# Softmax denominators from a column of ones, the second feed-forward product in f16 halves, and the last stage with the table stationary

## The diff under test

Three edits in one. First, V gets a seventeenth column of ones per head, written once; the product with V then yields the softmax denominators in PSUM, so ScalarE's exponential no longer accumulates them, and VectorE takes their reciprocal from PSUM. Second, ScalarE writes the relu of each hidden tile into one of four float32 buffers, and GpSimd makes an f16 high half and an f16 rest of it; w2 is split likewise once, after scaling by its largest magnitude, and each float32 matmul of the second product becomes three f16 matmuls; VectorE multiplies the result by one gain when it adds it. GpSimd's window copies for the next strip move to the middle of the splits. Third, in the last stage the table (32 columns) is stationary and the loaded data moves, 512 columns at a time, into 32 PSUM partitions per matmul; ScalarE copies the result, TensorE transposes it in four blocks, and VectorE adds one 128x512 block per job instead of four of 128x128. Its PSUM buffers go from eight to three pairs.

```diff
+            pe.wait_ge(mx_ready, 1)
+            pe.transpose(ps[1][0:2, 0, :], mx[:], ident[:]).then_inc(w2t, 1)
+            pe.wait_ge(mx_ready, 2)
+            pe.matmul(ps[2][:, 0, 0:2], ones[:], mdiag[:], start=True, stop=True).then_inc(w2t, 1)
...
+            v.wait_ge(w2_s, 16)
+            ch.then(v.tensor_reduce(mx[:, 0:1], w1_in[:].rearrange("p k q -> p (k q)"), AX.X, ALU.max,
+                                    apply_absolute_value=True))
+            v.tensor_reduce(mx[:, 1:2], w2_in[:].rearrange("p k f -> p (k f)"), AX.X, ALU.max,
+                            apply_absolute_value=True).then_inc(mx_ready, 1)
...
             for n in range(4):
-                v.tensor_copy(tok["w2T"][:, 4 * n:4 * n + 4, :], ps[4 + n][:]).then_inc(done, 1)
+                at = slice(4 * n, 4 * n + 4)
+                ch.link(v.tensor_scalar(tok["w2hi"][:, at, :], ps[4 + n][:], gain[:, 1, 1:2], None, ALU.mult))
+                v.scalar_tensor_tensor(out=tok["w2lo"][:, at, :], in0=ps[4 + n][:], scalar=gain[:, 1, 1:2],
+                                       in1=tok["w2hi"][:, at, :], op0=ALU.mult, op1=ALU.subtract).then_inc(done, 1)
...
-        V = sb("st_V", [HALF, 2 * 2 * NPAIR, P])
+        V = sb("st_V", [HALF, 2 * 2 * NPAIR, HEADS, HC + 1])
-        den = [sb(f"st_den{s}", [P, HEADS]) for s in range(2)]
...
-        h = sb("st_h", [P, FT, STOK])
+        cell, one_cell, pool_cell = sb("st_cell", [P, 1]), sb("st_one", [P, 1]), sb("st_pcell", [P, 1])
+        hr = [sb(f"st_hr{n}", [P, STOK]) for n in range(4)]
+        hhi, hlo = sb("st_hhi", [P, FT, STOK], F16), sb("st_hlo", [P, FT, STOK], F16)
...
-                        mm = pe.matmul(psO[64 * q:64 * q + 64, HC * g:HC * g + HC],
+                        mm = pe.matmul(psO[64 * q:64 * q + 64, (HC + 1) * g:(HC + 1) * (g + 1)],
                                        PT[s][:, 2 * j + hf, 64 * q:64 * q + 64],
-                                       V[:, 2 * (2 * r + q) + hf, HC * g:HC * g + HC],
+                                       V[:, 2 * (2 * r + q) + hf, g, :],
                                        start=(hf == 0), stop=(hf == 1))
...
-            pe.wait_ge(S[("relu_even", "relu_odd")[f % 2]], 8 * k + f // 2 + 1)
+            pe.wait_ge(S["h_split"], 2 * (FT * k + f + 1))
             for r in range(NPAIR):
-                mm = pe.matmul(psF[:, r * P:(r + 1) * P], h[:, f, r * P:(r + 1) * P], tok["w2T"][:, f, :],
-                               start=(f == 0 and r == 0), stop=(f == FT - 1), skip_group_check=True)
+                cols = slice(r * P, (r + 1) * P)
+                for n, (hp, wp) in enumerate(((hhi, "w2hi"), (hhi, "w2lo"), (hlo, "w2hi"))):
+                    mm = pe.matmul(psF[:, cols], hp[:, f, cols], tok[wp][:, f, :], start=(f == 0 and r == 0 and n == 0),
+                                   stop=(f == FT - 1 and n == 2), skip_group_check=True)
...
         def act_exp(act, i, u):
-            r, s = u // 2, u % 2
+            s = u % 2
             act.wait_ge(S["scores_read"], 8 * i + u + 1)
             wait(act, "turned_dve", 8 * i + u - 1)
-            if s == 0:
-
-                wait(act, "out_read", 4 * i + r - 1)
             for j in range(4):
 
-                ins = act.activation(Pr[s][:, j, :], Sm[s][:, j, :], ACT.Exp, scale=-1.0, bias=nmax[s][:, j:j + 1],
-                                     accum_out=den[r % 2][:, 4 * s + j:4 * s + j + 1])
+                ins = act.activation(Pr[s][:, j, :], Sm[s][:, j, :], ACT.Exp, scale=-1.0, bias=nmax[s][:, j:j + 1])
             ins.then_inc(S["probs_ready"], 1)
...
-            if u == 0 and n == 0:
-                wait(act, "ffn_done", k)
-            act.activation(h[:, 2 * u + n, :], psH[:], ACT.Relu).then_inc(S[("relu_even", "relu_odd")[n]], 1)
+            wait(act, "h_split", 2 * (FT * k + 2 * u + n - 3))
+            act.activation(hr[(2 * u + n) % 4][:], psH[:], ACT.Relu).then_inc(S[("relu_even", "relu_odd")[n]], 1)
...
         def dve_out(v, ch, i, r):
-            ch.link(v.reciprocal(rden[:], den[r % 2][:]))
+            po = psO[:, 0:HEADS * (HC + 1)].rearrange("p (g c) -> p g c", c=HC + 1)
             v.wait_ge(S["pv_done"], 8 * i + 2 * r + 2)
-            v.tensor_tensor(at[:].rearrange("p (g c) -> p g c", c=HC), psO[:, 0:P].rearrange("p (g c) -> p g c", c=HC),
+            ch.link(v.reciprocal(rden[:], po[:, :, HC]))
+            v.tensor_tensor(at[:].rearrange("p (g c) -> p g c", c=HC), po[:, :, 0:HC],
                             rden[:].unsqueeze(2).to_broadcast([P, HEADS, HC]), ALU.mult).then_inc(S["out_read"], 1)
...
-            v.tensor_tensor(flat(y), psF[:], flat(x1b), ALU.add).then_inc(S["ffn_read"], 1)
+            v.scalar_tensor_tensor(out=flat(y), in0=psF[:], scalar=tok["fgain"][:, 0:1], in1=flat(x1b),
+                                   op0=ALU.mult, op1=ALU.add).then_inc(S["ffn_read"], 1)
...
-            if att:
-                pool_windows(pool, i)
...
+            if ffn:
+                pool_split(pool, i - 2, 0, FT // 2)
+            if more:
+                pool_windows(pool, i + 1)
+            if ffn:
+                pool_split(pool, i - 2, FT // 2, FT)
+
+        def pool_split(pool, k, a, z):
+            if a == 0:
+                wait(pool, "ffn_done", k)
+            for f in range(a, z):
+                pool.wait_ge(S[("relu_even", "relu_odd")[f % 2]], 8 * k + f // 2 + 1)
+                pool.tensor_tensor(pool_cell[:], one_cell[:], one_cell[:], ALU.mult)
+                pool.tensor_copy(hhi[:, f, :], hr[f % 4][:]).then_inc(S["h_split"], 1)
+                pool.wait_ge(S["h_split"], 2 * (FT * k + f) + 1)
+                pool.tensor_tensor(hlo[:, f, :], hr[f % 4][:], hhi[:, f, :], ALU.subtract).then_inc(S["h_split"], 1)
...
-        SUB, NBUF, NBANK = 4, 6, 8
+        SUB, NBUF, NBANK = 4, 6, 3
...
-        ps = [ctx.enter_context(nc.psum_tensor(f"iv_ps{n}", [P, B * SUB * NBIN], F32)) for n in range(NBANK)]
+        rowmaj = [ctx.enter_context(nc.sbuf_tensor(f"iv_r{n}", [P, B * P], F32)) for n in range(NBANK)]
+        psR = [ctx.enter_context(nc.psum_tensor(f"iv_psR{n}", [P, B * P], F32)) for n in range(NBANK)]
+        psC = [ctx.enter_context(nc.psum_tensor(f"iv_psC{n}", [P, B * P], F32)) for n in range(NBANK)]
...
+            def turn(n):
+                pe.wait_ge(copied, n + 1)
+                if n >= NBANK:
+                    pe.wait_ge(added, n - NBANK + 1)
+                for b in range(B):
+                    mm = pe.transpose(psC[n % NBANK][:, P * b:P * b + P], rowmaj[n % NBANK][:, P * b:P * b + P], ident[:])
+                mm.then_inc(turned, 1)
+
             pe.wait_ge(f2_in, 16)
             for n, (g, c, q) in enumerate(jobs):
                 pe.wait_ge(y_in[n % NBUF], 16 * (n // NBUF + 1))
                 if n >= NBANK:
-                    pe.wait_ge(added, n - NBANK + 1)
-                for b in range(B):
-                    for s in range(SUB):
-                        at = NBIN * (SUB * b + s)
-                        mm = pe.matmul(ps[n % NBANK][:, at:at + NBIN], yt[n % NBUF][0:rows[g], s, P * b:P * b + P],
-                                       f2[0:rows[g], g, 2 * (SUB * c + s) + q, :], start=(b == 0 and s == 0), stop=False,
-                                       skip_group_check=True)
+                    pe.wait_ge(copied, n - NBANK + 1)
+                for s in range(SUB):
+                    mm = pe.matmul(psR[n % NBANK][NBIN * s:NBIN * s + NBIN], f2[0:rows[g], g, 2 * (SUB * c + s) + q, :],
+                                   yt[n % NBUF][0:rows[g], s, :], start=True, stop=True)
                 mm.then_inc(done, 1)
+                if n:
+                    turn(n - 1)
+            turn(len(jobs) - 1)
+
+        @block.scalar
+        def _(act):
+            for n in range(len(jobs)):
+                act.wait_ge(done, n + 1)
+                if n >= NBANK:
+                    act.wait_ge(turned, n - NBANK + 1)
+                act.copy(rowmaj[n % NBANK][:], psR[n % NBANK][:]).then_inc(copied, 1)
 
         @block.vector
         def _(v):
@@ -1818,12 +1890,10 @@
                     v.wait_ge(t_in[0], 16 * B * STRIPS // 2)
                 if g == 0 and c == 0 and q == 0:
                     v.wait_ge(t_in[1], 16 * B * STRIPS // 2)
-                v.wait_ge(done, n + 1)
-                for b in range(B):
-                    part = view[:, q, b, NBIN * (1 - g):NBIN * (2 - g), SUB * c:SUB * c + SUB]
-                    ins = v.tensor_tensor(part, ps[n % NBANK][:, SUB * NBIN * b:SUB * NBIN * (b + 1)]
-                                          .rearrange("e (n a) -> e a n", n=SUB), part, ALU.add)
-                ins.then_inc(added, 1)
+                v.wait_ge(turned, n + 1)
+                part = view[:, q, :, NBIN * (1 - g):NBIN * (2 - g), SUB * c:SUB * c + SUB]
+                v.tensor_tensor(part, psC[n % NBANK][:].rearrange("e (b n a) -> e b a n", b=B, n=SUB), part, ALU.add)\
+                    .then_inc(added, 1)
```

(59 more changed lines are left out.)

## The computation

```python
scores = (qg * kp).sum(axis=2)
attn = jax.nn.softmax(scores, axis=-1)
out = jnp.einsum('bghwn,bgchwn->bgchw', attn, vp)
...
q = _quantum_ffn(x1, phi_ffn)
h = jax.nn.relu(jnp.einsum('bsq,fq->bsf', q, w1) + b1)
ffn = jnp.einsum('bsf,ef->bse', h, w2) + b2
return _layernorm(x1 + ffn, gamma2, beta2)
...
U_plus = jnp.fft.irfft(Vf[None, :, :, None] * Uf_p[:, :, None, :], n=n, axis=1)[:, :sl]
out = jnp.einsum('btkd,k,kde->bte', U_plus, s, Mpp)
```

## Where the time went without the edit

| What | Before |
| --- | --- |
| median of three runs | 4804.03 us |
| the profiled execution, its own time | 4814.52 us |
| its span | 4812.8 us |
| PE / PEld / DVE / ACT / POOL busy over the span | 81% / 62% / 63% / 48% / 9% |
| stretch 1000 to 2000 us (strips): PE / DVE / ACT / POOL busy | 885.31 / 705.13 / 506.43 / 84.12 us |
| the same stretch: granted TensorE clock | 0.86 |
| stretch 4500 to 4813 us: PE / DVE busy | 263.54 / 58.32 us |
| the same stretch: granted clock, DMA share, GB/s | 0.58, 0.53, 152 |
| first issue of the last stage (L1772) | 4561.76 us |

### One profiled run, no edit

One profiled execution on the slowest core, in us unless ns is written; L12 is line 12 of the kernel. 1 busy time (PEld: TensorE's weight loads), 2 busy tenths in 40 slices (PEclk: granted clock), 3 DMA queues, 4 the chain that ended last, 5 costly groups with the idle time before them and its releaser, 6 DMA issues. The chain is left out here.

```text
span 4812.8 us, 149078 instructions
## 1 busy us (share of the span) xinstructions
PE 3879.7 (81%) x60937; PEld 3000.9 (62%) x60937; DVE 3017.3 (63%) x9964; ACT 2326.4 (48%) x5096; POOL 437.5 (9%) x644
## 2 busy tenths in 40 slices
PE   0798888888888889888885224699999799897798
PEld 0566666666766667666664212477777577665598
DVE  4366676776776777777674443477777677665511
ACT  0345545454454554554541112477777577665500
POOL 1000100101001010010001000111111111111000
PEclk9678898897898888888886557799999999998855
DMA  7100000000000000000002347433333433434364
GB/s 274 32 14 16 18 16 19 20 16 18 16 22 18 16 20 20 16 18 16 21 7 86 57 105 219 89 75 75 75 74 73 89 75 72 82 79 89 84 193 141
DMA packets 262344, 296.58 MB, mean 62 GB/s; under 512 B 129917, under 2 KB 196109, under 8 KB 256325
## 3 DMA queue, kind: packets, MB, share of 16 engines
q1 hardware_dynamic: 261777, 289.42, 23.5%
q0 software_dynamic: 32, 0.00, 0.0%
HBM read 155.85 MB, written 133.52 MB: 60 GB/s over the span
## 5 line engine op out<-in xcount | busy, mean ns | idle before, releaser
L1719 DVE COPY cm_W<-cm_ring 128x512 f32<-128x512 f32 x1472 | 956.9, 693 | 293.9 <-PE cm_ring L1588 280.6
L1678 ACT COPY cm_W<-cm_ring 128x512 f32<-128x512 f32 x1472 | 934.9, 701 | 328.7 <-PE cm_ring L1588 327.8
L1608 PE MATMUL cm_Zp<-cm_W,cm_X 128*16 128x128 f32 x23552 | 816.2, 276 | 23.8 <-issue 23.0
L1608 PEld LDWEIGHTS cm_Zp<-cm_W,cm_X 128*16 128x16 f32 x23552 | 583.0, 97 | 122.2 <-issue 39.4
L606 PE MATMUL st_psF<-k_w2T,st_h 128*128 128x128 f32 x4096 | 594.0, 295 | 0.0
L546 PE MATMUL st_psT<-k_ident,st_Pr 128*98 128x128 f32 x2048 | 389.6, 322 | 245.4 <-ACT st_Pr L666 155.2
L666 ACT ACTIVATE st_Pr<-st_Sm,st_nmax 128x196 f32<-128x196 f32 x1024 | 455.8, 447 | 255.7 <-DVE st_nmax L762 254.9
L1588 PE MATMUL cm_ring<-cm_V,cm_M 54*128 54x128 f16 x11776 | 512.1, 220 | 72.6 <-DMA cm_M<-mrows 47.4
L606 PEld LDWEIGHTS st_psF<-k_w2T,st_h 128*128 128x128 f32 x4096 | 522.1, 203 | 77.7 <-issue 76.9
L1588 PEld LDWEIGHTS cm_ring<-cm_V,cm_M 54*128 54x128 f16 x11776 | 347.4, 95 | 266.5 <-issue 218.0
L546 PEld LDWEIGHTS st_psT<-k_ident,st_Pr 128*98 128x98 f32 x2048 | 252.1, 147 | 372.5 <-ACT st_Pr L666 220.0
(11 more groups left out here) (289 smaller groups left out, 4763.9 us busy)
## 6 DMA issues: line engine op xcount, KB each, us to landing
st_strip<-xn_strips SPq DMA_DIRECT2D x32, 746.0 KB, 4.2
cm_Y<-y_bins SPq DMA_DIRECT2D x46, 512.0 KB, 4.0
zd<-cm_Zs SPq DMA_DIRECT2D x184, 128.0 KB, 4.0
cm_Zt<-zd SPq DMA_DIRECT2D x46, 512.0 KB, 3.6
yinv<-cm_Yi SPq DMA_DIRECT2D x46, 512.0 KB, 3.0
xn_strips<-pr_xpad SPq DMA_DIRECT2D x32, 490.0 KB, 9.9
cm_M<-mrows SPq DMA_DIRECT2D x48, 288.0 KB
y_bins<-fw_y SPq DMA_DIRECT2D x32, 384.0 KB
```

The lines of the kernel that those rows point to most:

```text
L1608: mm = pe.matmul(Zp[32 * j:32 * j + 16, s // 4, P * (s % 4):P * (s % 4) + P], X[unit % 2][:, n, r, 1 - w:3 - w].rearrange("d v s b -> d (v ...
L1678: act.copy(w_part(r, 2 * k + n, 1), ring[n][:, 1, :].rearrange("d (s c) -> d c s", c=2 * BINS))\
L1719: v.tensor_copy(w_part(r, 2 * k + n, 0), ring[n][:, 0, :].rearrange("d (s c) -> d c s", c=2 * BINS))\
```

## Measured

The kernel now needs 8.1% more time.

The changed kernel takes 5189.31 us (median of four runs, 5183.52 to 5202.79) against 4805.65 us before: a ratio of 1.081, 95% interval 1.0778 to 1.0842. It is 8% slower, where 4% faster was forecast.

The account below looks back on a forecast made before the run. TensorE was taken to set the pace in the strip loop, and transfers in the changed last stage. From 4804 us, less 109 (loop) and 87 (last stage), plus 8 (scaling), came 4616 us, range 4530 to 4700 us.

Parts of the forecast that it names:

- its sum for VectorE: Strip loop: VectorE, at 705 of 1000 us, begins to bind in some units and takes back about 2 us a step.
- GpSimd has room, and should keep pace: Strip loop: GpSimd needs at most 33 us a step for 16 tiles and waits 788 us of 1000.
- The strongest way to slower: Strip loop: GpSimd's splits slow or slow VectorE, ScalarE waits for buffers; 6 us a step more, 4917 us; slower outcomes 0.05.
- The f16 product saves 4.4 us a step: Second product in the strip loop: three f16 matmuls take 0.18 us against 0.24 us, a quarter of 17.5 us goes.
- The exponentials give back 1 us a step: Strip loop: exponentials lose 188 ns of accumulator reading each, shortening the transposes' waits by perhaps 1 us a step.
- The last stage saves 87 us, the scaling of weights costs 8 us: Last stage of 251 us becomes transfer-bound, 41 MB in 164 us, saving 87 us; scaling the weights adds about 8 us.

## Looking back

### Why the prediction was wrong

The main cause of the measured slowdown is that GpSimd's splits hold up VectorE. With the splits taken out of the changed kernel (ScalarE writes the f16 high half, the low half is left out, TensorE has as many products) it took 4879.76 us in place of 5189.31 us. With the splits alone added to the kernel before, where nobody reads their results or waits for them, the time was 5291.86 us against 4811.27 us. In the trace of the changed kernel, VectorE instructions that start during GpSimd's 128x512 cast (0.64 us) or subtraction (1.23 us) and have two SBUF inputs, or are scalar operations from SBUF to SBUF, are held until it ends. Many of VectorE's 128x4 instructions of 0.16 us take up to 1.1 us for it. VectorE's time in a step went from 57.6 to 71.4 us, ScalarE's exponentials waited 18.4 us a step for VectorE in place of 8.4 us, and the step went from 74.6 to 88.75 us.

The step of the prediction that failed is its sum for VectorE: it took back 2 us a step for VectorE beginning to bind, counted GpSimd's splits only as GpSimd's own 33 us, and put what they do to VectorE at nothing. Measured, VectorE took 13.8 us a step more.

**GpSimd has room, and should keep pace.** True, and not the question. It needed 33 us a step, TensorE waited 8.1 us for it in the whole span, and the cost fell on its neighbour. The idle time of an engine did not say what its work does to another. The kernel before could show little of it, with GpSimd busy for 9% of the span.

**The strongest way to slower.** The forecast named it, with GpSimd slowing VectorE down, at 6 us a step, and gave all slower outcomes a chance of 0.05. The mechanism came, with 14.2 us a step; the other half of that sentence, ScalarE waiting for the four buffers, did not come (no wait of ScalarE on GpSimd stands in the trace's list). The 6 us came from no row, and the chance given to it was too small.

**The f16 product saves 4.4 us a step.** The term was right as work and wrong as time. With the step of 74.6 us in place of the 71 us taken, the term would have been 4.6 us. Three f16 products leave TensorE 50.9 us of work at full clock a step where the float32 one left 56.0, so 5.1 us went. Yet the kernel with them (4879.76 us, no splits) is 134 us slower than the one with the float32 product and all else alike (4745.28 us; some 8 us of the difference are the scaling of the weights). What the sum lacked is the granted clock. It moves between full and half inside every step. Busy times of stretches of 3 us in the kernel before (columns: stretch, length, busy us of PE, PEld, DVE, ACT, POOL with instructions, granted clock, DMA share, GB/s):

```profile
1701.19:1704.19 3.00, 1.14 (x18) 0.33 (x17) 2.80 (x22) 2.24 (x3) 3.00 (x10) 0.96 0.00 0
1704.19:1707.19 3.00, 1.43 (x5) 0.76 (x5) 0.79 (x6) 2.30 (x10) 1.72 (x2) 0.50 0.00 0
1707.19:1710.19 3.00, 3.00 (x26) 1.95 (x25) 0.69 (x1) 2.47 (x8) 0.00 (x0) 0.50 0.00 0
1710.19:1713.19 3.00, 2.39 (x28) 0.99 (x12) 1.43 (x10) 2.75 (x10) 0.00 (x0) 0.90 0.00 0
```

TensorE is busy 1.1 and 1.4 of 3 us while it waits for the first exponential of the step, the clock falls to half (1.2 GHz), stays there through 3 us of full work, and is back near full (2.4 GHz) after that. After the change a step has more such places (the same columns):

```profile
1726.26:1729.26 3.00, 1.26 (x36) 1.05 (x33) 2.70 (x17) 0.00 (x0) 0.00 (x0) 0.88 0.01 3
1729.26:1732.26 3.00, 1.22 (x18) 0.59 (x19) 2.79 (x17) 1.81 (x5) 0.00 (x0) 0.50 0.00 0
1732.26:1735.26 3.00, 3.00 (x20) 2.19 (x19) 2.79 (x9) 1.35 (x3) 2.67 (x6) 0.50 0.00 0
...
1744.26:1747.26 3.00, 0.84 (x5) 0.64 (x4) 2.20 (x10) 1.88 (x4) 0.91 (x2) 0.50 0.29 87
1747.26:1750.26 3.00, 3.00 (x30) 2.02 (x28) 2.42 (x5) 2.99 (x6) 2.30 (x3) 0.50 0.09 33
1750.26:1753.26 3.00, 3.00 (x44) 2.09 (x42) 2.86 (x6) 0.09 (x1) 1.95 (x3) 0.50 0.00 0
```

TensorE is busy 1.2 of 3 us while VectorE is busy 2.8, and then works full out at half the clock. So time is lost in the wait and again behind it. The Trainium skill, TensorE: Matmul & The Clock Gate, HAM oscillation, describes a kernel that swings between the two levels like this, there behind waits for transfers; the traces here show the swing. The busy time lost to the clock was 9.7 us a step before, 11.6 us with the float32 product, 19.0 us with three f16 ones and 20.6 us after. With the splits alone added to the kernel before, 12.3 of the 15.2 us more a step were lost to the clock and only 3.9 us to idle time. That f16 work is not slow, nor the clock's loss due to it, is borne out by a fourth product for each hidden tile and block of 128 tokens: 64 matmuls more per step, the clock from 0.74 to 0.81, the step from 79.4 to 80.1 us, with a new wait of 3.1 us in it during which instructions were being loaded. That less work lowers the clock isn't a rule, though: with two products the clock stayed at 0.74 and the step fell to 75.8 us. Why the clock falls so much more often with three f16 products than with float32, where waits differ by 2 us a step, stays open.

**The exponentials give back 1 us a step.** The wait did shrink by that much, and the step did not. TensorE's waits for the exponentials in 22 steps (us in total, times, longest us), before and with denominators and last stage alone:

```profile
PE st_psT L546 <- ACT st_Pr L666: 113.1, 88, 2.7
```

```profile
PE st_psT L548 <- ACT st_Pr L666: 85.7, 73, 2.3
```

That is 1.2 us a step less, and TensorE's idle time fell from 8.5 to 7.4 us a step. But its busy time lost to the clock rose from 9.7 to 11.6 us, and the step was 75.1 us against 74.6. Why the clock fell where waits were shorter stays open too.

**The last stage saves 87 us, the scaling of weights costs 8 us.** Measured 78 and 7.6 us. The stage went from 251.0 to 172.7 us against 164 forecast, at 249 GB/s against 250. Bytes over a rate estimated from the same trace was a sound term; the 9 us missing are the 2.1 MB of the stage's own table, which the 41 MB left out (43.0 MB moved). And the four side-by-side products took 1.9 us a job at half clock against 1.7.

In sum: the kernel before took 4811 us beside these runs. The last stage and the new denominators take off 66 us (4745 us); by landmarks in the traces the stage is 76 us shorter, the loop some 10 us longer. The f16 product adds 134 us (4880 us), and GpSimd's splits 310 us more make the 5189 us of the kernel after. That last time was measured beside 4806 us for the kernel before, so on an equal footing the splits are some 315 us.

### What to carry to other kernels

Before moving work to an idle GpSimd, list what VectorE does meanwhile. In these traces its instructions with two SBUF inputs, and its scalar operations from SBUF to SBUF, waited for the end of the GpSimd instruction they came into, so many short VectorE instructions beside few long GpSimd ones is a bad mix: 0.16 us became up to 1.1 us. The price can be had in one run: add the work for nobody to the kernel as it is.

On a TensorE that is near its limit but waits for a chain, multiply its work by the granted clock before taking a saving for time: where the chain sets the pace, less work can come back as half clock. A loop body that grows can cost too: with 64 matmuls more a step, instructions were loaded anew in every step. And three edits timed as one hide a good one: the last stage gave back 78 us inside a kernel that lost 384.

### What the runs showed of the hardware that was not expected

- A GpSimd instruction that only writes (128x1024 memset, 0.95 us) holds VectorE's scalar operations from SBUF to SBUF (a 128x4 one from 0.17 to 1.1 us) and its 128x8 reciprocal from SBUF (199 to 499 ns on the mean), but leaves products of two SBUF tiles at 277 ns and the statistics of 128x128 tiles at 280 ns. A GpSimd instruction that reads holds the products too (448 ns on the mean, 589 ns in the kernel after), but not a product with one input in PSUM (291 ns). The copies out of PSUM did not lengthen in any run (688 to 690 ns).
- The half clock outlasts its cause: adding 12 us of VectorE time to a step cost TensorE 3.9 us of idle time and 12.3 us of clock.
- With four f16 products in place of three, TensorE stood 3.1 us at the head of every step with no semaphore to end it. In the loop the instruction queue q8 brought 198 blocks (3.24 MB, nine a step, one of them within each of these waits), and none with three products. That the loading is the cause was not tested.
